# Encoder layers: the diagonal term of the cluster scores added on TensorE and the probabilities made in the step of their scores; combining: weights copied two turns ahead

### What is the reference?

```python
# end of the first layer: six weighted expert rows of each token, the shared part, a layer norm
routed = zeros((T, H)).at[token_buf].add((yb * w_buf).reshape(E * CAP, H))
h = _layernorm(h + routed + shared)
# second layer, each of L = 4 rounds, H = 12 heads
q, k, v, c = heads(x @ Wq[i] + bq[i]), heads(x @ Wk[i] + bk[i]), heads(x @ Wv[i] + bv[i]), heads(x @ Wc[i] + bc[i])
cn = norm(c, axis=-1, keepdims=True)
s1 = 1.0 - einsum('bhld,bhrd->bhlr', c, c) / (cn * swapaxes(cn, -1, -2)) + eye
p1 = softmax(s1, axis=-1)
s2 = einsum('bhld,bhrd->bhlr', q, k) * scale
p2 = softmax(s2, axis=-1)
ctx = einsum('bhlr,bhrd->bhld', 0.5 * p1 + 0.5 * p2, v)
attn_out = layer_norm(ctx @ Wo[i] + bo[i] + x, g1[i], b1[i])
h = gelu(attn_out @ Wi[i] + bi[i])
x = layer_norm(h @ Wo2[i] + bo2[i] + attn_out, g2[i], b2[i])
```

### Which lines change?

In combining, the weights have four buffers, and ScalarE copies those of turn t + 2 when the adds of turn t are done, ahead of the stores of turn t. VectorE starts the adds of a turn and lays the statistics and the norm of the turn before between them; the last add writes one of two buffers.

In the attention, TensorE writes minus the identity into the banks of the cluster scores with six products, and the scores are added to that. The exponential then gives the diagonal its factor e, and GpSimd's product is gone. VectorE sums, divides and adds the probabilities in the step of A. The scores come ahead of the transposes of the context, the turned tokens have a place of their own in PSUM, and ScalarE copies the input columns of the next turn earlier.

```diff
--- before.py
+++ after.py
@@ -853,7 +853,7 @@
...
-        b = buffers(ctx, nc, "cb", G=(PAIR, AHEAD, TOPK, WIDTH), w6=(PAIR, TOPK), a=(PAIR, TOPK, WIDTH), st=(PAIR, 6), mv=(PAIR, 2),
+        b = buffers(ctx, nc, "cb", G=(PAIR, AHEAD, TOPK, WIDTH), w6=(PAIR, AHEAD, TOPK), a=(PAIR, TOPK, WIDTH), out=(PAIR, 2, WIDTH), st=(PAIR, 6), mv=(PAIR, 2),
...
         @block.scalar
         def _(act):
-            with act.Fori(2, TURNS + 2) as n:
-                m, t = n - 1, n - 2
-                act.wait_ge(s["a5"], m)
-                act.activation(b["w6"][:], keep["w6"][:, t, :], ACT.Copy).then_inc(s["w6"], 1)
+            def weights(t, u):
+                act.activation(b["w6"][:, u], keep["w6"][:, bass.ds(t, 1), :].rearrange("p o k -> p (o k)"), ACT.Copy).then_inc(s["w6"], 1)
+
+            def turn(n, t, u, ahead):
+                if ahead:
+                    act.wait_ge(s["imm"], 1)
+                    act.wait_ge(s["a5"], n - 2)
+                    weights(t + 2, (u + 2) % AHEAD)
+                act.wait_ge(s["imm"], 1)
                 act.wait_ge(s["x_ps"], n)
                 act.activation(keep["XT"][:, :, bass.ds(t * PAIR, PAIR)], p["p1"][:, 0:3 * PAIR].rearrange("p (c r) -> p c r", c=3),
                                ACT.Copy).then_inc(s["xT"], 1)
...
+            for t in range(2):
+                weights(t, t)
+            for t in range(AHEAD):
+                turn(t + 2, t, t, True)
+            with act.Fori(1, TURNS // AHEAD - 1) as i:
+                for u in range(AHEAD):
+                    turn(AHEAD * i + u + 2, AHEAD * i + u, u, True)
+            for t in range(TURNS - AHEAD, TURNS):
+                turn(t + 2, t, t % AHEAD, t + 2 < TURNS)
...
-            with dve.Fori(0, TURNS // AHEAD) as i:
+            def added_up(n, t, u, k):
+                if k == 0:
+                    dve.wait_ge(s["w6"], n)
+                    dve.wait_ge(s["imm"], 1)
+                    dve.wait_ge(got[u], 16 * (t // AHEAD) + 16 if isinstance(t, int) else 16 * t[1] + 16)
+                else:
+                    dve.wait_ge(added[k - 1], n)
+                at = t if isinstance(t, int) else t[0]
+                before = b["a"][:, k - 1, :] if k else keep["Y"][:, bass.ds(at, 1), :].rearrange("p o w -> p (o w)")
+                to = b["a"][:, k, :] if k < TOPK - 1 else b["out"][:, u % 2, :]
+                dve.scalar_tensor_tensor(to, b["G"][:, u, k, :], b["w6"][:, u, k:k + 1], before, ALU.mult, ALU.add).then_inc(added[k], 1)
+
+            def turn(n, t, u, prev, m):
+                was = b["out"][:, (u + 1) % 2, :]
+                if prev:
+                    dve.wait_ge(s["imm"], 1)
+                    dve.wait_ge(s["a5"], m)
+                    dve.bn_stats(b["st"][:], was).then_inc(s["st"], 1)
+                if n is not None:
+                    added_up(n, t, u, 0)
+                if prev:
+                    dve.wait_ge(s["imm"], 1)
+                    dve.wait_ge(s["st"], m)
+                    dve.bn_aggr(b["mv"][:], b["st"][:]).then_inc(s["mv"], 1)
+                if n is not None:
+                    added_up(n, t, u, 1)
+                if prev:
+                    dve.wait_ge(s["mv"], m)
+                    dve.tensor_scalar(b["ve"][:], b["mv"][:, 1:2], 1e-5, None, ALU.add).then_inc(s["ve"], 1)
+                if n is not None:
+                    for k in range(2, TOPK - 1):
+                        added_up(n, t, u, k)
+                if prev:
+                    dve.wait_ge(s["rstd"], m)
+                    dve.wait_ge(s["X"], m - 1)
+                    dve.tensor_scalar(b["xn"][:], was, b["mv"][:, 0:1], b["rstd"][:], ALU.subtract, ALU.mult).then_inc(s["xn"], 1)
+                if n is not None:
+                    added_up(n, t, u, TOPK - 1)
+
+            for t in range(AHEAD):
+                turn(t + 2, t, t, t > 0, t + 1)
+            with dve.Fori(1, TURNS // AHEAD) as i:
                 for u in range(AHEAD):
                     n = AHEAD * i + u + 2
...
+                    turn(n, (AHEAD * i + u, i), u, True, n - 1)
+            turn(None, None, 0, True, TURNS + 1)
...
+        x_at = 512 + SET * PATCHES
+        tokens_ps = p["s2q"][:, x_at:x_at + 3 * PAIR]
...
+            units = ((2, 0), (1, 0), (0, 1), (1, 1), (0, 0), (2, 1))
+
+            def diagonals():
+
+                for g, im in units:
+                    half = g if g < 2 else im
+                    rows = slice(64 * half, 64 * half + 64)
+                    pe.matmul(p["s1k"][64 * im:64 * im + 64, 512 * g:512 * g + SET * PATCHES], keep["ident"][rows, rows], b["eye"][rows, :], start=True, stop=False)
+
+            def scores(ps, left, right, sem, first=True):
+                for g, im in units:
                     half, at = (g, PATCHES * im) if g < 2 else (im, PAIR)
                     rows = slice(64 * half, 64 * half + 64)
-                    mm = pe.matmul(ps[64 * im:64 * im + 64, 512 * g:512 * g + SET * PATCHES], left[rows, at:at + SLOT], right[rows, :, at:at + PATCHES], start=True, stop=True)
+                    mm = pe.matmul(ps[64 * im:64 * im + 64, 512 * g:512 * g + SET * PATCHES], left[rows, at:at + SLOT], right[rows, :, at:at + PATCHES], start=first, stop=True)
                 mm.then_inc(sem, 1)
 
-            def turn_back(T, newest, context):
+            def turn_back(T, newest):
                 pe.wait_ge(s["imm"], 1)
                 pe.wait_ge(s["xn"], T)
-                pe.wait_ge(s["n2"], newest)
-                pe.wait_ge(s["CT"], context)
+                pe.wait_ge(s["xT"], T - 1)
+                pe.wait_ge(s["shifted"], newest)
                 for c in range(3):
                     for half in range(2):
...
+                        mm = pe.matmul(tokens_ps[64 * half:64 * half + 64, c * PAIR:(c + 1) * PAIR], b["xn"][:, c * 64:c * 64 + 64], keep["ident"][0:PAIR, 0:PAIR], start=True, stop=True)
                 mm.then_inc(s["x_ps"], 1)
 
...
-                if T is not None and A is None:
-                    turn_back(T, T if B is None else B, T)
...
+                if A is not None:
+                    pe.wait_ge(s["imm"], 1)
+                    pe.wait_ge(s["PT0"], A - 1)
+                    pe.wait_ge(s["PT1"], A - 1)
+                    diagonals()
+                    pe.wait_ge(s["imm"], 1)
+                    pe.wait_ge(s["cT"], A)
+                    pe.wait_ge(s["cd"], A)
+                    scores(p["s1k"], b["cT"], b["cd"], s["s1_ps"], False)
+                if B is not None:
+                    pe.wait_ge(s["imm"], 1)
                     pe.wait_ge(s["C"], B)
                     for a in range(2):
                         mm = pe.transpose(ct_ps[:, a * 128:(a + 1) * 128], b["C"][:, a * HALF:(a + 1) * HALF], keep["ident"][:, :])
                     mm.then_inc(s["ct_ps"], 1)
-                if A is not None:
+                if T is not None:
+                    turn_back(T, A if A is not None else T if B is None else B)
+                if B is not None:
                     pe.wait_ge(s["imm"], 1)
...
                     pe.wait_ge(s["CT"], B)
                     pe.wait_ge(s["shifted"], B if A is None else A)
...
-                if B is not None:
-                    dve.wait_ge(s["E1x"], B)
-                    dve.tensor_reduce(b["z1"][:], b["E1"][:], AX.X, ALU.add).then_inc(s["z1"], 1)
-                if T is not None:
                     dve.wait_ge(s["imm"], 1)
                     dve.wait_ge(s["st"], T)
                     dve.bn_aggr(b["mv"][:], b["st"][:]).then_inc(s["mv"], 1)
-                if B is not None:
-                    dve.wait_ge(s["z1"], B)
-                    dve.reciprocal(b["rz1"][:], b["z1"][:]).then_inc(s["rz1"], 1)
-                if T is not None:
                     dve.wait_ge(s["mv"], T)
                     dve.tensor_scalar(b["ve"][:], b["mv"][:, 1:2], 1e-12, None, ALU.add).then_inc(s["ve"], 1)
-                if B is not None:
-                    dve.wait_ge(s["rz1"], B)
-                    dve.tensor_tensor(b["E1"][:], b["E1"][:], each(b["rz1"][:]), ALU.mult).then_inc(s["P1"], 1)
-                    dve.wait_ge(s["P1"], B)
-                    dve.wait_ge(s["P2"], B)
-                    dve.tensor_tensor(b["P"][:, :, 0:PATCHES], b["E1"][:], b["E2"][:], ALU.add).then_inc(s["P"], 1)
...
                     dve.tensor_tensor(b["E2"][:], b["E2"][:], each(b["rz2"][:]), ALU.mult).then_inc(s["P2"], 1)
+                    dve.wait_ge(s["E1"], A)
+                    dve.tensor_reduce(b["z1"][:], b["E1"][:], AX.X, ALU.add).then_inc(s["z1"], 1)
+                    dve.wait_ge(s["z1"], A)
+                    dve.reciprocal(b["rz1"][:], b["z1"][:]).then_inc(s["rz1"], 1)
+                    dve.wait_ge(s["rz1"], A)
+                    dve.tensor_tensor(b["E1"][:], b["E1"][:], each(b["rz1"][:]), ALU.mult).then_inc(s["P1"], 1)
+                    dve.wait_ge(s["P1"], A)
+                    dve.wait_ge(s["P2"], A)
```

(64 more changed lines are left out.)

### What does the profiler show before the change?

One profiled execution on the slowest core, in us unless ns is written; L12 is line 12 of the kernel. 1 busy time (PEld: TensorE's weight loads), 2 busy tenths in 40 slices (PEclk: granted clock), 3 DMA queues, 4 the chain that ended last, 5 costly groups with the idle time before them and its releaser, 6 DMA issues. The chain is left out here.

```text
span 4799.9 us, 122897 instructions
## 1 busy us (share of the span) xinstructions
PE 3779.5 (79%) x45850; PEld 3143.0 (65%) x45850; DVE 2331.0 (49%) x5803; ACT 1762.4 (37%) x4578; POOL 1747.9 (36%) x1933
## 2 busy tenths in 40 slices
PE   7999699799999995138878788778878788767880
PEld 6777689688888884126656566556656566556870
DVE  5878566522222222557752677237752677233113
ACT  4555344312122221125543455345543555331330
POOL 0111155534444442015543455335533455321116
PEclk9999799899999997568989888888989989867995
DMA  1100320055565663200000000000000000023552
GB/s 44 27 27 24 119 73 0 32 196 204 207 214 204 210 211 129 60 24 0 0 10 1 13 0 0 10 13 0 0 10 1 13 0 0 1 65 103 171 167 63
DMA packets 133725, 317.65 MB, mean 66 GB/s; under 512 B 31204, under 2 KB 78806, under 8 KB 133482
## 3 DMA queue, kind: packets, MB, share of 16 engines
q1 hardware_dynamic: 103226, 259.56, 16.7%
q0 software_dynamic: 30384, 56.46, 3.4%
HBM read 263.28 MB, written 52.75 MB: 66 GB/s over the span
## 5 line engine op out<-in xcount | busy, mean ns | idle before, releaser
L821 DVE TENSOR_TENSOR ex_inter<-ex_gu,ex_sg 116x192 f32<-116x192 f32 x512 | 150.7, 352 | 683.4 <-ACT ex_sg L782 683.4
L725 PE MATMUL ex_gu<-ex_xT,ex_wgu 128*116 128x192 f32 x2048 | 368.0, 333 | 15.3 <-DVE ex_xT L815 13.2
L725 PEld LDWEIGHTS ex_gu<-ex_xT,ex_wgu 128*116 128x116 f32 x2048 | 329.0, 181 | 51.9 <-issue 50.9
L682 POOL DMA_INDIRECT pair_out<-ex_ys,ex_marks x192 | 193.3, 1007 | 457.7 <-ACT ex_ys L793 416.5
L1220 PE MATMUL ba_cv<-lw_wo,bf_h 128*98 128x192 f32 x1536 | 292.0, 356 | 45.0 <-ACT keep_XT L1416 45.0
L782 ACT ACTIVATE ex_sg<-ex_gu 116x192 f32<-116x192 f32 x512 | 127.8, 337 | 513.7 <-PE ex_gu L730 513.7
L1220 PEld LDWEIGHTS ba_cv<-lw_wo,bf_h 128*98 128x98 f32 x1536 | 274.7, 183 | 59.5 <-issue 52.3
L1314 DVE TENSOR_TENSOR bf_y<-ba_cv,bf_hb 98x192 f32<-98x192 f32 x128 | 45.8, 358 | 447.8 <-PE ba_cv L1220 447.8
L953 POOL TENSOR_TENSOR ba_rstd<-ba_ve,keep_half 98x1 f32<-98x1 f32 x128 | 139.8, 1092 | 324.1 <-DVE ba_ve L1273 324.1
L689 POOL DMA_INDIRECT ex_xe<-x_rows,ex_ids x192 | 195.4, 1018 | 75.7 <-issue 57.9
L1436 POOL TENSOR_TENSOR ba_E<-ba_E,ba_eye 128x588 f32<-128x588 f32 x128 | 171.2, 1337 | 122.8 <-ACT ba_E L1384 122.8
(11 more groups left out here) (324 smaller groups left out, 11124.1 us busy)
## 6 DMA issues: line engine op xcount, KB each, us to landing
ex_wgu<-wgu SPq DMA_DIRECT2D x128, 696.0 KB, 5.8
ex_wdn<-wdn SPq DMA_DIRECT2D x64, 768.0 KB
mx_cur<-wa SPq DMA_DIRECT2D x57, 675.0 KB, 4.2
pair_out<-rt_zeros SPq DMA_DIRECT2D x32, 588.0 KB
cb_G<-pair_out SPq DMA_DIRECT2D x32, 441.0 KB
la_xp<-xp SPq DMA_DIRECT2D x32, 294.0 KB, 2.8
moe_out<-mx_ob SPq DMA_DIRECT2D x57, 96.0 KB, 4.0
mx_w<-w SPq DMA_DIRECT2D x1, 4608.0 KB, 14.4
```

The source lines that it names most:

```text
L682: pool.indirect_dma_start(d["pair_out_rows"], bass.IndirectOffsetOnAxis(ap=marks[:, 3 * i + c:3 * i + c + 1], axis=0), b["ys"][:, i % 2, c ...
L725: pe.matmul(bank[half][f], w[:, at:at + FC], x[:, 0, :], start=half == 0, stop=False)
L821: dve.tensor_tensor(b["inter"][:, at, f, :], p["gu"][0:FC, 512 * f + CAP:512 * f + 2 * CAP], b["sg"][:, f, :], ALU.mult).then_inc(inter[f], 1)
```

### How long did it take before?

| what | value |
|---|---|
| median of three runs | 4803.76 us (4800.52 to 4810.98) |
| the profiled execution: own time, span | 4801.63 us, 4799.9 us |
| mean granted TensorE clock of the profiled execution | 0.888 |
| busy: PE, DVE, ACT, POOL | 79%, 49%, 37%, 36% of the span |
| first add of combining to its last norm | 1875.20 to 2106.81 us |
| first to last output add of the attention turns | 2145.6 to 4081.1 us, 127 records, by their starts |

### What was predicted before the run?

Combining was taken as bound by a chain through four engines, the encoder's attention by VectorE's order. 4804 - 115 (combining) - 70 (attention) gave 4619 us, between 4570 and 4675 us.

### What happened to the run time?

The kernel now needs 5.7% less time.

The changed kernel takes 4527.19 us (4524.61 to 4531.48, four runs) against 4803.75 us: a ratio of 0.9431, 95% interval 0.9417 to 0.9444, 277 us less where 185 us were forecast, and below the range.

A forecast was written before the change was run, and what follows sets the result against it.

The forecast's parts named there:

- Combining: Combining block: a turn falls from 7.35 to about 3.6 us, saving 3.7 us in each of 31 turns, some 115 us.
- The loads: Combining block: loads four turns ahead should keep up with the shorter turn.
- The attention's turn at full clock: Encoder attention: a turn falls from 10.37 to 9.8 us; 0.55 us saved in each of 128 turns, 70 us.
- The product that GpSimd no longer makes: Encoder attention: without GpSimd's 1.33 us product, VectorE's product falls from 1.89 us towards 0.77, returning 1.1 us a turn.
- The sums and reciprocals in their new order: Encoder attention, VectorE: once interleaved, they now follow one another, costing about 0.5 us a turn.
- the products on TensorE: Encoder attention: six added products take about 0.9 us in all, against near 2.1 us idle on TensorE.
- The turns at the fallen clock: Encoder attention: turns of 11.85 us at clock 0.83, about twice in five, pay a little more with less TensorE room.
- The way to a slower time: Encoder attention: late probabilities and added products in TensorE's path cost 141 us, giving about 4830 us; chance of slower 0.03.

### Why was the prediction wrong?

The direction was right and the size was not: 185 us were forecast, 277 were measured, and 4527 us lies below the range of 4570 to 4675 us. The measured gain has two main causes. Combining no longer waits in each turn for its weights and its reciprocal root: with that change alone the kernel takes 122 us less. In the encoder, GpSimd's product no longer holds up VectorE, and TensorE, which waits less, keeps its full clock in all 120 full turns of the attention; together with a shorter last step of each layer the attention takes 150 us less by the traces. The kernel before without GpSimd's product, and so without the diagonal's factor, took 188 us less. That and the 122 us add up to 310 us; the change falls 33 us short of it, which fits what the traces show of making the diagonal on TensorE in the new order: a turn of 9.85 us instead of 9.42 costs some 53 us in 120 turns, and the last steps give back 21 us.

- **Combining, 115 us forecast from a turn of 3.6 us: right, a little small.** The turn became 3.21 us, because the norm's steps overlap with adds that do not depend on them: the durations of its rows add up to 3.61 us. The block's span fell by 123.6 us. The loads kept up: behind the first turn VectorE waits for none.
- **The attention's turn at full clock, 9.8 us forecast: right, 9.85 us measured.** Both terms hold. The product that GpSimd no longer makes was to give back 1.1 us: with it left out of the kernel before, the turn fell from 10.37 to 9.42 us, 0.95 us. The sums and reciprocals in their new order were to cost 0.5 us, and the products on TensorE nothing: 9.85 against 9.42 is 0.43 us, and with the six products left out of the changed kernel the turn at full clock was 9.85 us as well.
- **The turns at the fallen clock, said to go on twice in five and to pay a little more: wrong, and the step that failed.** None is left. Before, 48 of 120 turns were lengthened, by 67.5 us in all, as the granted clock fell to 0.50 in them. The forecast took the falls as given from outside, and asked only what a turn pays for one. They depended on what TensorE did in its turn. With the six products left out of the changed kernel, 24 long turns came back and the time rose by 35 us; six dead products (products that nothing reads) in TensorE's wait for the probabilities in the kernel before took the first layer's long turns away at the same turn of 10.37 us, 324.0 us instead of 342.0 for the layer; and the kernel before without GpSimd's product, with TensorE's work as it was, had none in a turn of 9.42 us. More work in the turn and a shorter turn both keep the clock.
- **The last step of each layer: not in the sum.** Between the last two output adds of a layer it took 12.85 us and takes 7.5, 21 us in four layers. With combining and the products as changed and the attention in its old order, the step stays at 12.85 us, so the new order shortens it; which of its moves does was not separated.
- **The way to a slower time, TensorE's path longer by 1.1 us a turn: it did not come, though its mechanism is real.** With the products on TensorE and the attention in its old order, the output projection stands behind the products, VectorE's last add waits 0.56 us for it, and the turn is 9.97 us where it was 9.42 without them; the kernel took 4552.60 us. The new order as a whole brought the turn to 9.85 us, where that add waits for nothing.

By the traces the miss of some 90 us is 67 us of long turns and 21 us of last steps, and 9 us more from combining, less 8 us in the attention's full-clock turns, which had been put at 70 us and gave 62; the rest lies outside these stretches and between the profiled runs and the medians, and was not followed up.

Not settled: what in TensorE's waiting lets the clock fall. In a full-clock turn, TensorE's listed waits come to 2.0 us in the kernel before (the longest 1.40) and 1.6 us in the changed kernel without the products (the longest 1.30), and both lost the clock. They come to 1.1 us in the changed kernel (one wait) and to 0.9 and 1.0 us in the kernel before with dead products and without GpSimd's product (the longest 0.42 in both), and these kept it. The sum, the longest wait and the place of the waits change together here, and no run takes them apart.

### What carries over to other kernels?

Where a profile shows the granted clock of TensorE falling inside a steady loop, ask what the change does to TensorE's waits before taking the falls as fixed: here dead products in a wait of TensorE, which did not set the turn, took 18 us off a layer's attention of 342 us. Look for a VectorE operation that takes more than twice its like beside an operation of GpSimd: with GpSimd's left out it took 0.77 us instead of 1.89, and in turns in which VectorE's started first it took 0.77 us too. Count the steps that fill and drain a pipeline on their own, since a new order of the steps can pay there too: here it took each layer's last step from 12.85 to 7.5 us.

### What did the runs show of the hardware?

A product of VectorE and one of GpSimd that both read two operands from SBUF did not run side by side here: whichever started first ran at its own speed, and the other took longer. In the kernel before with dead products on TensorE, VectorE's product of 0.77 us took 1.89 where it started 0.08 us behind GpSimd's of 1.33, and GpSimd's took 1.77 where VectorE was 0.20 us ahead; the pair was over 1.97 us after its first start in both orders. GpSimd's reciprocal root in the attention took 1.11 us beside a VectorE product of two SBUF operands; after the change it runs beside a VectorE product that reads one of its operands from PSUM, and it takes 0.55 us and that product 0.77. The Trainium skill, "SBUF — State Buffer", section "Who interferes with whom", says the same: "Issue order, not op shape, decides who blocks." The trace agrees, with both orders in one run.

TensorE's granted clock fell to 0.50 in a loop whose longest wait was 1.4 us, and dead work of about 1.2 us a turn kept it at 1.00 in the full turns of that loop. The Trainium skill, "TensorE: Matmul & The Clock Gate", section "A second HAM failure mode: psum-queue depth-cycling", tells of a kernel in which frequent short idle times between groups of products make the clock go down and up. The trace of before agrees: in each layer it falls and comes back again and again, each fall lengthening two turns of about five.
